# Normalisation scalings cut into smaller pieces among other work, and a reordered prologue, in a fused block of two attentions and two slot layers

## The diff under test

In the third block the normalisation of the next batch's input (four tiles) leaves the start of step 3: one tile is scaled after the maxima at s0 of that step, one after s1, two after s2. The row scaling of the tasks 3 to 6 is cut in two: four tiles in phase 2, four in phase 3, each half with a semaphore count of its own that PE waits for; POOL's tasks get the same counts, with both halves in phase 2. In the prologue the 1.5 MB of w_qkv come in three transfers of 1,024 columns, and PE starts the transposes of each third when it has landed. DVE takes the moments of batch 0, for which x must have landed, ahead of its two copies of amat; the scaling of batch 0 stands ahead of the low part of amat. DVE's two copies of cmat go to ACT, its three constant casts to POOL.

```diff
+            def dve_tiles(self, dve, call, src, dst, tiles):
+                _, moments, _, rstd = self.bufs
+                dve.wait_ge(self.rstd, call + 1)
+                for t in tiles:
+                    ins = nc.vector.tensor_scalar(dst(t), src(t), moments[:, t, 0:1], rstd[:, t:t + 1],
+                                                  ALU.subtract, ALU.mult)
+                if self.n - 1 in tiles:
+                    ins.then_inc(self.done, 1)
...
+        def scale_rows(engine, queue, k, m):
+
+            _, moments, _, rstd = fnorm.bufs
+            queue.wait_ge(fnorm.rstd, k + 1)
+            for t in range(m * TILES, (m + 1) * TILES):
+                ins = engine.tensor_scalar(rows1[:, t, 0:D], ffn_rows(k)(t), moments[:, t, 0:1], rstd[:, t:t + 1],
+                                           ALU.subtract, ALU.mult)
+            ins.then_inc(s_rows, 1)
...
-                elif m == 0:
-                    pe.wait_ge(fnorm.done, k + 1)
+                else:
+                    pe.wait_ge(s_rows, 2 * k + m + 1)
...
             if j == 2 and k < POOL_TASKS:
-                fnorm.pool_apply(pool, k, ffn_rows(k), lambda t: rows1[:, t, 0:D])
+                for m in range(2):
+                    scale_rows(nc.gpsimd, pool, k, m)
...
             if j == 2 and POOL_TASKS <= k < LAST:
-                fnorm.dve_apply(dve, k, ffn_rows(k), lambda t: rows1[:, t, 0:D])
+                scale_rows(nc.vector, dve, k, 0)
+            if j == 3 and POOL_TASKS <= k < LAST:
+                scale_rows(nc.vector, dve, k, 1)
...
-                        sp.dma_start(wqkv_sb[:, :], w_qkv).then_inc(s_w, 16)
+                        for c in range(3):
+                            part = slice(c * INNER, (c + 1) * INNER)
+                            sp.dma_start(wqkv_sb[:, part], w_qkv[:, part]).then_inc(s_w[c], 16)
...
                         for n in range(H // 8):
-                            act.wait_ge(s_m, 2 * n + 1)
-                            nc.scalar.activation(cmat[:, 8 * n:8 * n + 8:2, :],
-                                                 bank[4 + 2 * n][:, :].rearrange("p (j d) -> p j d", d=D), ACT.Copy)
+                            for e in range(2):
+                                act.wait_ge(s_m, 2 * n + e + 1)
+                                nc.scalar.activation(cmat[:, 8 * n + e:8 * n + 8:2, :],
+                                                     bank[4 + 2 * n + e][:, :].rearrange("p (j d) -> p j d", d=D), ACT.Copy)
...
-                        pe.wait_ge(s_w, 16)
                         for n in range(6):
+                            if n % 2 == 0:
+                                pe.wait_ge(s_w[n // 2], 16)
...
+                        dve.wait_ge(s_x, 16)
+                        norm.dve_moments(dve, 0, lambda t: xs(0, t))
                         for n in range(H // 8):
                             dve.wait_ge(s_a[1], n + 1)
                             nc.vector.tensor_scalar(amat_f[:, 8 * n + 1:8 * n + 8:2, :],
                                                     bank[3][:, :].rearrange("p (j d) -> p j d", d=D), DH ** -0.5, None,
                                                     ALU.mult).then_inc(s_ac[1], 1)
-                        dve.wait_ge(s_x, 16)
-                        norm.dve_moments(dve, 0, lambda t: xs(0, t))
+                        norm.dve_apply(dve, 0, lambda t: xs(0, t), lambda t: xn[:, t, :])
                         dve.wait_ge(s_ah, 1)
                         nc.vector.tensor_tensor(amat[1][:, :, :], amat_f[:, :, :], amat[0][:, :, :], ALU.subtract)
-                        norm.dve_apply(dve, 0, lambda t: xs(0, t), lambda t: xn[:, t, :])
-                        for n in range(H // 8):
-                            dve.wait_ge(s_m, 2 * n + 2)
-                            nc.vector.tensor_copy(cmat[:, 8 * n + 1:8 * n + 8:2, :],
-                                                  bank[5 + 2 * n][:, :].rearrange("p (j d) -> p j d", d=D))
-                        dve.wait_ge(s_const, 64)
-                        nc.vector.tensor_copy(pick16[:, :], fpick[:, :])
-                        nc.vector.tensor_copy(rowmask16[:, :, :].rearrange("p a k -> p (a k)"), fmask[:, :])
-                        nc.vector.tensor_copy(causal16[:, :, :, :].rearrange("p a b k -> p (a b k)"), fcausal[:, :])\
-                            .then_inc(s_cast, 1)
...
+                        pool.wait_ge(s_const, 64)
+                        nc.gpsimd.tensor_copy(pick16[:, :], fpick[:, :])
+                        nc.gpsimd.tensor_copy(rowmask16[:, :, :].rearrange("p a k -> p (a k)"), fmask[:, :])
+                        nc.gpsimd.tensor_copy(causal16[:, :, :, :].rearrange("p a b k -> p (a b k)"), fcausal[:, :])\
+                            .then_inc(s_cast, 1)
...
                             if n == 1 and p == 2 and not final:
                                 norm.dve_moments(dve, b + 1, src(b + 1))
-
-                        if p == 3 and not final:
-                            norm.dve_apply(dve, b + 1, src(b + 1), lambda t: xn[:, t, :])
+                            if p == 3 and not final:
+                                norm.dve_tiles(dve, b + 1, src(b + 1), lambda t: xn[:, t, :], [range(0, 1), range(1, 2), range(2, 4)][n])
+
```

More of the change, by code:

```diff
@@ L334, in hybrid_block @@
         s_blocks = sem("ffn_blocks_zeroed")
+        s_rows = sem("ffn_rows_scaled")
         s_lk = sem("ffn_logits_kept")
@@ L756, in hybrid_block @@
                 fcausal = tmp("fcausal", [P, 4 * P])
-                s_w = sem("qkv_weights_loaded")
+                s_w = [sem(f"qkv_weights_loaded{c}") for c in range(3)]
                 s_wo = sem("out_weights_loaded")
```

## The program it belongs to

```python
x = x + attn_a(layernorm(x))   # 16 heads, windows of 5x16 keys and one first token, heads mixed by w_th
x = x + ffn(layernorm(x))      # 64 slots: top 8 routing, one GRU step, slot attention, gather back
x = x + attn_b(layernorm(x))   # 16 heads of 64, rotary, full causal softmax over 512 keys
x = x + ffn(layernorm(x))

def _layernorm(x, axis=-1, eps=1e-05):
    m = jnp.mean(x, axis=axis, keepdims=True)
    v = jnp.var(x, axis=axis, keepdims=True)
    return (x - m) / jnp.sqrt(v + eps)
```

## Where the time went without the edit

| what | us |
|---|---|
| median of 3 runs | 1453.95 (1453.41 to 1458.9) |
| the profiled execution: time, span | 1453.76, 1451.8 |
| PE busy | 1353.4 (93%) |
| DVE busy | 857.8 (59%) |
| ACT busy | 835.3 (58%) |
| POOL busy | 375.8 (26%) |
| PE's scores (L1609) waiting for ACT's exponentials, 560 us to the end | 29.1 in 24 waits |
| of these, waits of over 5 us | three, ending at 819.67, 1028.70 and 1238.46 |
| input x: issue starts, time to landing | 1.79, 16.9 |
| last DVE instruction of the prologue block ends | 26.3 |

### Its profile

How to read it: one execution, slowest core, us unless ns; L and a number is a source line. 1 busy time by engine, 2 the same in 40 slices (tenths; PEclk the granted TensorE clock), 3 DMA queues, 4 the chain that set the end, 5 groups by cost and what they waited for, 6 DMA issues and landing times.

```text
span 1451.8 us, 27164 instructions
## 1 busy us (share of the span) xinstructions
PE 1353.4 (93%) x10211; PEld 1043.0 (72%) x10211; DVE 857.8 (59%) x2172; ACT 835.3 (58%) x2128; POOL 375.8 (26%) x401
## 2 busy tenths in 40 slices
PE   5999999999999996899999899999899999899987
PEld 4778878797887874577777667777567677667664
DVE  3436255454635456786775686675685766686533
ACT  3453353626345332688587587676676785776741
POOL 1114141223304113432332232232232223223010
PEclk9999999999999998899999999999999999999998
DMA  5510000000000001111111011011011111011000
GB/s 173 98 55 30 1 1 1 1 1 1 2 1 1 1 1 58 59 44 37 38 59 44 16 59 44 24 66 52 16 52 45 37 59 52 30 38 51 16 1 15
DMA packets 38480, 50.20 MB, mean 35 GB/s; under 512 B 7696, under 2 KB 19792, under 8 KB 37968
## 3 DMA queue, kind: packets, MB, share of 16 engines
q1 hardware_dynamic: 36736, 47.16, 9.8%
q10 hardware_dynamic: 1616, 1.32, 0.3%
HBM read 10.70 MB, written 4.19 MB: 10 GB/s over the span
## 4 chain that ended last, share of the span: by engine, by line
PE 40%; DVE 11%; ACT 6%; issue 3%; POOL 2%; DMA 0%; SPq 0%; POOLq 0%; DVEq 0%; PEldq 0%
PE bank L1609 9%; PE bank L1657 7%; PE bank L1639 7%; PE bank L1592 4%; PE bank L1693 4%; DVE r_ntop L1845 3%; ACT r_prob L1735 3%; PE bank L1588 2%; PE bank L1632 2%; DVE r_by_cos L1836 1%; POOL r_crossed L1782 1%; PE bank L1617 1%; DVE r_ctxT L1879 1%; DVE r_kT L1827 1%; DVE r_xn L224 1%
## 5 line engine op out<-in xcount | busy, mean ns | idle before, releaser
L1735 ACT ACTIVATE r_prob<-bank,r_ntop 128x512 f32<-128x512 f32 (+3 forms) x512 | 264.5, 525 | 230.4 <-DVE r_ntop L1845 228.9
L1845 DVE TENSOR_REDUCE r_ntop<-bank 128x1 f32<-128x512 f32 (+3 forms) x512 | 220.7, 482 | 73.0 <-PE bank L1617 72.0
L1782 POOL TENSOR_TENSOR r_crossed<-r_crossed,rope_sb 128x512 f32<-128x512 f32 x128 | 169.5, 1327 | 250.8 <-DMA r_crossed<-r_straight 250.6
L1609 PE MATMUL bank<-r_kT,r_qT 64*128 64x256 f32 (+1 forms) x1536 | 195.4, 373 | 29.8 <-ACT r_prob L1735 29.1
L1609 PEld LDWEIGHTS bank<-r_kT,r_qT 64*128 64x128 f32 x1536 | 128.2, 190 | 74.3 <-issue 68.1
L1639 PE MATMUL bank<-ident,r_prob 128*128 128x128 f32 x1280 | 178.8, 279 | 0.3 <-ACT r_ctxT L1746 0.3
L1639 PEld LDWEIGHTS bank<-ident,r_prob 128*128 128x128 f32 x1280 | 146.1, 142 | 20.9 <-issue 11.2
L1192 ACT ACTIVATE prob<-shifted 128x392 f32<-128x392 f32 x64 | 34.5, 540 | 206.0 <-DVE shifted L1344 206.0
L1657 PE MATMUL bank<-r_probT,r_vals 128*64 128x512 f32 (+3 forms) x1024 | 152.0, 439 | 0.0
L1751 ACT ACTIVATE r_probT<-bank 128x512 f32<-128x512 f32 x256 | 147.5, 609 | 2.8 <-PE bank L1639 2.8
L1657 PEld LDWEIGHTS bank<-r_probT,r_vals 128*64 128x64 f32 x1024 | 67.8, 136 | 91.4 <-issue 82.0
(11 more groups left out here) (248 smaller groups left out, 2368.7 us busy)
## 6 DMA issues: line engine op xcount, KB each, us to landing
r_crossed<-r_straight SPq DMA_DIRECT2D x256, 128.0 KB, 2.0
wqkv_sb<-in_L_attn_a_w_qkv_dram SPq DMA_DIRECT2D x1, 1536.0 KB, 7.9
wide<-in_L_attn_b_wqkv_dram SPq DMA_DIRECT2D x3, 512.0 KB, 3.5
out_dram<-x SPq DMA_DIRECT2D x6, 256.0 KB, 2.8
unmixed<-cmat SPq DMA_DIRECT2D x8, 128.0 KB, 3.1
wide<-unmixed SPq DMA_DIRECT2D x1, 1024.0 KB, 4.7
mixed<-wide SPq DMA_DIRECT2D x1, 1024.0 KB, 4.3
cmat<-mixed SPq DMA_DIRECT2D x8, 128.0 KB, 5.7
```

The costliest lines, as they stand in the source:

```text
L1609: nc.tensor.matmul(dst[e][:, at + lo:at + hi], qT[rows[e], p, t * P:(t + 1) * P], kT[rows[e], p, lo:hi], start=(at + lo == 0), stop=False, ...
L1735: ins = nc.scalar.activation(prob[:, p % 2, e, OFF[t]:OFF[t] + w], SB[sring.slot((p, n, e))][:, at:at + w], ACT.Exp, bias=ntop[:, p % 2, e ...
L1782: nc.gpsimd.tensor_tensor(crossed[:, g % C, :], crossed[:, g % C, :], rope_sb[:, 1, :], ALU.mult)\
L1845: ins = nc.vector.tensor_reduce(ntop[:, p % 2, e, t:t + 1], SB[sring.slot((p, n, e))][:, at:at + w], AX_X, ALU.max, negate=True)
```

## Expected

PE, nearly always busy, was taken to bound the kernel, standing still mainly for DVE's late row maxima. Three waits with their clock (-18.6), other batches and halved rows (-2) and prologue (+2.6) gave -18 us: 1436 us, range 1429 to 1447.

## On the chip

Run time went down by 1.1%.

The changed kernel takes 1439.11 us (median of 5 runs, 1431.62 to 1443.94); the kernel before took 1456.31 us beside it (5 runs, 1453.41 to 1458.9). The ratio is 0.9891 with a 95% interval of 0.9859 to 0.9924, so some 16 us were won; the two medians lie 17.2 us apart.

The account below looks back on a forecast made before the run.

Parts of the forecast that it names:

- The waits: Attention with rotary, step 3 in three places: maxima ahead of the next input's scaling shrink PE's 5.14 us waits by 3.2 each.
- The clock: Behind each of the three long PE waits: granted clock stays up instead of 0.77 over 13 us, 3.0 us more each.
- The other batches: Step 3 of the other four attention batches: shorter PE waits, some 2 us together with the halved row scaling.
- Halved row scaling: Row scaling of 2.13 us cut in two: some 2 us together with the other four batches' shorter waits; POOL's tasks nothing.
- The prologue: Kernel start: transposes some 4 us earlier, but DVE's copies wait for x and PE idles some 7 us; loss 2 to 3.

## Afterwards

### Why the prediction was right

**The waits: right.** The prediction said that in three steps of attn_b the scaling of the next input stands ahead of DVE's row maxima, and that with the maxima first PE's three waits of 5.14 us would shrink to about 1.9 us. With that scaling moved behind the maxima and spread over three places, and the rest of the kernel as before, the kernel took 1438.94 us against 1454.61, ratio 0.9888 (0.9854 to 0.9921); the full change had 0.9891 (0.9859 to 0.9924). This one part is the cause of the whole gain that the time shows. The three waits were 1.87, 1.88 and 1.89 us in the trace of the full change, 9.8 us less together, where 9.6 were forecast.

**The clock: right in kind, too large in size.** The prediction took another 3.0 us for each of the three waits from a higher granted clock behind it, 9.0 us, and it priced all three by the first, which had the lowest clock: over the 13 us behind them it was 0.77, 0.80 and 0.86 in the kernel before. From the end of each wait to the next transpose of the input PE ran the same 66 or 67 matmuls in 11.22, 10.91 and 10.17 us before and in 9.87, 8.54 and 8.55 us after, so the clock gave back 5.3 us. Behind the first of the three waits it still fell, to 0.87 over 13 us. The granted clock shows its two levels, 1.2 and 2.4 GHz, in the matmuls of both kernels: the twelve score matmuls behind a wait take 2.08 us at the lower one and 1.15 us at the higher, and groups that lie across a change take something between (1.26 us behind the first wait after). The Trainium skill, "TensorE: Matmul & The Clock Gate", section "HAM oscillation — how this bites in real kernels", tells of the same two-sided cost, idle time and then slower matmuls behind it. The traces agree, with 4.13 us of idle time and 2.45 us of busy time won in two batches that begin at 831.27 us before and 830.48 after.

**Order and pieces.** With the scaling left in one piece behind the maxima the kernel took 1449.42 us against 1454.61, ratio 0.9953 (0.9926 to 0.9979), which is 5 of the 16 us by the medians and 7 by the ratios. PE stood idle about as little as in the spread form (6.31 and 8.33 us in two pairs of batches against 6.64 and 7.54), but its busy time was 199.11 and 198.60 us against 196.56 and 196.62. So the clock is an effect of its own, and not only a shadow of the idle time. Why it fell in all three steps is only in part seen. The block in one piece pushed the task's row scaling back, and a second wait of 2.09, 1.15 and 2.10 us came some 4.4 us behind that of 1.9 us; but in one of the three steps the clock had fallen before the second wait began, and with the spread scaling a second wait of 1.46 us was followed by no fall. Over the four kernels that have the spread scaling, the clock fell in six of the twelve steps that were traced, and in all three with one piece. Their runs had mean granted clocks of 0.980 to 0.983, and those with one piece 0.975.

**The other batches: right, and somewhat more than forecast.** The prediction gave them and the halved row scaling some 2 us together. In two other batches PE's wait at the same step, 1.21 us each, went altogether, which is 2.4 us. It went with the input's scaling spread alone and stayed, at 1.22 us, with the rows halved alone, so it belongs to the spread.

**Halved row scaling: not seen in the time.** With the rows halved alone the kernel took 1454.9 us against 1453.48, ratio 0.9998 (0.9974 to 1.0022), and both parts together without the new prologue took 1438.33 us, not less than the spread scaling alone by more than the scatter. In the trace the halving takes 1.08 and 1.98 us of PE's idle time from two pairs of batches once the scaling is spread; a wait of 1.46 us that the undivided rows leave before the row transposes shrinks to 0.42 us.

**The prologue: right for the block, open for the kernel.** The prediction let DVE's wait for x, now ahead of copies that PE needs, cost 2 to 3 us. In the trace the second block begins 2.55 us later, but several steps of the chain were off. The transposes began 2.3 us earlier and not some 4. DVE starts on x at 18.98 us, PE stands for 5.45 us (the prediction said some 7), and DVE's second copy starts at 23.08 us and not at 21.5: PE, behind that pause, made the products between the copies at a granted clock of 0.50. The low part of amat starts at 25.81 us and not at about 24. In the time this hardly shows: the new prologue alone gave 1455.71 us against 1454.61, ratio 1.0006 (0.9987 to 1.0025), an interval with room for no loss and for one of 3 us. With the moments put back behind the copies the second block began 3.4 us earlier than in the changed kernel, and the time fell by 0.5 us only, to 1438.6. Where the rest goes is seen in one execution only, in which the clock fell to 0.50 between 60 and 70 us. A rough measure over all runs is mean time x mean granted clock, meant to take the clock's share out:

| kernel | runs | mean, us | clock | product, us |
|---|---|---|---|---|
| before | 19 | 1454.9 | 0.977 | 1421 |
| input's scaling spread alone | 4 | 1438.5 | 0.983 | 1414 |
| the same scaling in one piece behind the maxima | 10 | 1447.9 | 0.975 | 1412 |
| row scaling halved alone | 12 | 1453.6 | 0.976 | 1419 |
| new prologue alone | 10 | 1455.4 | 0.978 | 1423 |
| both parts in attn_b, old prologue | 6 | 1438.1 | 0.981 | 1411 |
| full change | 5 | 1439.0 | 0.981 | 1412 |
| full change, moments behind the copies | 4 | 1437.8 | 0.980 | 1408 |

By it the new prologue costs 1 to 2 us, the place of the moments 4, and the undivided rows 2. The product scatters by 1 to 4 us from run to run, and 0.001 of the clock is 1.5 us of it, so none of these is shown. That DVE's wait for x is what delays the block is shown; that it costs the kernel anything is not.

**The sum: its size owes something to luck.** The forecast was 1436 us and the time 1439.11 us. In the two profiled executions the attn_b part, from its first input transpose to the end, took 898.07 us before and 877.75 after, 20.3 us less, where the prediction had 20.6. But it is made up otherwise: PE's idle time fell by 14.6 us, of which the three waits are 9.8 and the two others 2.4, and its busy time by 5.7 us on balance, of which 5.3 lie behind the three waits. The clock, the term that was mis-sized, gave 5.3 us for 9.0, and idle time that the prediction hadn't counted made up for it. Ahead of attn_b the kernel after had lost 3.4 us, for the 2.6 forecast.

### What to carry to other kernels

Work that has slack should not stand in an in-order queue ahead of work that another engine is waiting for; put it behind, in pieces no longer than the slack at each place, because a long piece can move the wait to the next reader, as it did here (a wait of 1.2 to 2.1 us at the row transposes, and 5 to 7 us won in place of 16). Price a wait of TensorE twice, once by its idle time and once by the busy time of the matmuls behind it, and compare the busy time of the same matmuls in both traces to see the second. Price each wait by its own stretch, and not all by the worst. In a prologue, don't wait for the load that comes last in front of copies that the chain needs: here that made an early start of 2.3 us into a block that began 2.55 us later.

### What the runs showed of the hardware

A wait of about 2 us can cost as much clock as one of 5 us, and can also cost none. In the changed kernel a wait of 1.87 us was followed by a clock of 0.87 over 13 us, and the same wait of 1.88 and 1.89 us by 1.00. Behind the waits of 5.14, 5.15 and 5.15 us of the kernel before it was 0.77, 0.80 and 0.86. With the scaling in one piece behind the maxima PE waited 1.88 and 2.09, 1.89 and 1.15, and 1.90 and 2.10 us in the three steps, each pair some 4.4 us apart, and the clock was 0.88, 0.85 and 0.87 over 13 us; with the scaling spread and the rows undivided, pairs of 1.88 and 1.46 us and of 1.89 and 1.44 us, 3.8 us apart, were followed by 1.00.

The same four tiles took DVE 2.49 us in the long steps before and 0.41 + 0.33 + 0.60 = 1.34 us in the spread places; four tiles in the prologue with POOL idle took 1.11 us. Before, POOL's product of 1.26 us and a scaling of 0.62 us ran at the same time. The Trainium skill, "SBUF — State Buffer", section "SBUF: two separate sides", describes the port pair that VectorE and GpSimd share as an exclusive lock, held for a whole instruction. The 1.15 us between 2.49 and 1.34 are about one such product long, so the trace agrees. But in these steps DVE didn't keep the 1.15 us. In the changed kernel POOL's product meets the rotation of the queries (r_qT) instead, which follows the first tile, and this takes 1.79 us in each of the three steps, where it took 0.68: all but 0.04 us came back there. What the spread changed is the place of the work more than DVE's time for it.

The clock may fall in one execution and not in another of the same work: between 60 and 120 us, where the kernel before and the one with the scaling in one piece have the same instructions, the granted clock was 1.00 in the one and 0.90 in the other. The intervals here were 3 to 6 us to either side with 4 to 19 runs of each kernel, so smaller changes could not be told apart by the time, only by the trace.
